# Joined rows of a graph attention layer: places, weights and row turns moved between engines and in time

## The chip, the cores and the metric

The program runs on one core of a Trainium2 chip. The metric is the device time of one launch, in microseconds (us). Engines go by their names in the profile: PE (matrix products, with PEld for its weight loads), DVE, ACT, POOL and SP.

## What is computed

1250 tokens of 512 numbers go through one graph layer. First come an attention over the edges of a graph with four heads and a mixing attention; both are added to the token. The last part is a mixture of 32 experts, two for each token, of 98 places each:

```python
x = x + _L0_gnn_ref(xn, edge_index, ...) + _L0_mix_ref(xn[None], ...)[0]
x = x + _L0_ffn_ref(_layernorm(x, axis=-1)[None], ...)[0]
...
vals, idx = jax.lax.top_k(probs, K)
vals = vals / jnp.clip(vals.sum(-1, keepdims=True), 1e-09)
a = idx.reshape(BTK)
oh = jax.nn.one_hot(a, N, dtype=jnp.int32)
rank = jnp.cumsum(oh, axis=0) - oh
pos = jnp.take_along_axis(rank, a[:, None], axis=1)[:, 0]
keep = pos < C
dest = jnp.where(keep, a * C + pos, N * C)
...
w = vals.reshape(BTK) * keep.astype(x.dtype)
...
y_flat = jnp.where(contrib[:, None] <= 1e-12, x_flat, y_flat)
```

A token that finds no place at either expert keeps its normalized row instead.

## The kernel before

The tokens are ten tiles of 125, and two tiles make a group, so there are five groups, 0 to 4. The program is a chain of stages, each a block with one instruction stream per engine; a block ends when all its streams have ended. Three of them matter here.

**stage_attend** does the four heads, five groups each. For one group PE makes scores of two tiles (L1804), turns them (L1793), makes the next group's queries into bank c, and multiplies by the values (`outs`, L1822: `outs(0)` for the first tile, `outs(1)` for the second). DVE and ACT do the softmax between these (`mask`, `largest`, `weigh`, `low`), and DVE adds the result to the row (`add`, L1699).

In the last head the groups are unrolled, and the class `Join` puts the next part into the same streams while attention still runs. For group g-1, while group g is attended, these steps follow each other:

- `root` and `add_base`: the hidden row is normalized and added to the base, into `j_x` (DVE, with two square roots on ACT).
- `normalize`: `j_x` is layer-normed into `j_row` (DVE, L1223). `copy_row` on ACT makes a second copy of the row, since a token had one row for each of its two experts, each with that expert's weight and the token's number.
- `turn`: PE turns `j_row` into bank c (L1240); ACT copies it out (`copy_turned`, L1247).
- `gate`: PE makes the gate logits from the turned row (L1258).
- `pick`: DVE finds the two best experts and counts the tokens of each (L1266 to L1283). `weigh` on ACT gives the ratio of the two weights.
- `count`: PE counts how many tokens chose each expert earlier (L1298).
- `route`: DVE makes the two weights, reads the ranks out of the bank (L1312), makes places and final weights, and adds the row to `j_x` for tokens without a place (L1331).
- `scatter`: POOL writes the rows of a group to their places in DRAM, four indirect DMAs for a group (L1159).

PE's stream for one group of the last head, in the order in which it is written, is scores, turns, queries, `outs(0)`, `turn(g-1)`, first half of `outs(1)`, `gate(g-1)`, second half of `outs(1)`, `count(g-1)`. DVE's is softmax, `route(g-2)`, `normalize(g-1)`, `add(0)`, `pick(g-1)`, `add(1)`. Each engine takes its stream strictly in this order:

```python
outs(0, range(NT)).then_inc(out_done, 1)
...
    join.turn(pe, g - 1, banks.turn, ident)
pe.wait_ge(prob_t_ready, 2 * nth)
if final and g:
    outs(1, range(NT // 2))
    join.gate(pe, g - 1, banks.logit)
    outs(1, range(NT // 2, NT)).then_inc(out_done, 1)
    join.count(pe, g - 1, banks.rank)
```

**stage_tail** does the same steps for group 4, which has no attention left to run beside, and the `route` and `scatter` of group 3. On SP it issues the first expert weights (`load_first`) and then the stores of `j_x` (`store_acc`).

**stage_experts** runs the 32 experts. For each it loads 98 rows from the places (`e_rows`, L2312, which needs every scatter landed), multiplies twice, scales by the weight that lies in each row, and adds the result to the token's row in DRAM. Weights come through a ring of four.

## Time and profile before

| | us |
|---|---|
| median of 3 runs | 1857.82 |
| the runs | 1857.82, 1858.28, 1850.99 |
| the profiled execution | 1843.84 |
| its span, first to last instruction | 1842.1 |
| busy: PE, PEld | 1628.2, 1340.3 |
| busy: DVE, ACT, POOL | 1035.0, 485.6, 188.1 |

The mean granted clock of TensorE was 0.953 of full speed. A profile is one execution; its span leaves out 1.7 us of the time. An engine's stream is in order, so an instruction that waits holds up all that stands behind it on its engine. In the timeline of an engine a row gives the start, the duration, the operation with its tiles, and in square brackets for how long the engine stood idle before it and who released it. Tiles whose names begin with a_ belong to attention, with j_ to `Join`, with e_ to the experts. Tiles that differ in their buffer number alone are shown under one name.

### The profile page before, as it was taken

How to read it: one execution, taken by the hardware profiler on the slowest of the kernel's cores; microseconds unless marked ns; L12 is line 12 of the kernel's file. 1: busy time of each engine (PE TensorE's matmuls, PEld its weight loads, DVE VectorE, ACT ScalarE, POOL GpSimd, SP SyncE). 2: the span in 40 equal slices, each digit the busy share in tenths (PEclk: the TensorE clock that was granted, in tenths of full speed). 3: DMA queues.
4: the chain of work that ended last, by engine and by line, in shares of the span. 5: the costliest groups of instructions: out<-in, count | busy, mean ns of one | idle time of the engine just before them, and what ended most of it. 6: DMA issues, size and time to landing. Idle time of an engine off the chain costs nothing. (4 is left out here: it accounts for less than half of the span.)

```text
span 1842.1 us, 25716 instructions
## 1 busy us (share of the span) xinstructions
PE 1628.2 (88%) x8978; PEld 1340.3 (73%) x8978; DVE 1035.0 (56%) x2333; ACT 485.6 (26%) x882; POOL 188.1 (10%) x183
## 2 busy tenths in 40 slices
PE   4889668879999889999999999999999883899993
PEld 3777333337888679988889888998898773788882
DVE  7336769985554255645544554555467765455551
ACT  3122100013332021212211221122133322455551
POOL 0800000000000044410000000000100112121121
PEclk8999889988999999999999999999999986899996
DMA  5001540004442143312011210111110217799995
GB/s 154 1 0 35 208 169 18 18 18 172 171 171 92 53 125 95 100 55 88 24 42 47 70 47 30 53 49 36 40 58 27 71 61 268 248 332 329 335 315 129
DMA packets 97809, 200.39 MB, mean 109 GB/s; under 512 B 5757, under 2 KB 8573, under 8 KB 97685
## 3 DMA queue, kind: packets, MB, share of 16 engines
q1 hardware_dynamic: 75758, 150.53, 24.3%
q0 software_dynamic: 8592, 22.45, 5.1%
q10 hardware_dynamic: 13399, 26.64, 4.2%
q8 instruction: 34, 0.56, 0.1%
q14 instruction: 26, 0.21, 0.0%
HBM read 148.94 MB, written 55.77 MB: 111 GB/s over the span
## 5 line engine op out<-in xcount | busy, mean ns | idle before, releaser
L580 PE MATMUL c_acc<-c_src_hot,c_dst_hot 125*128 125x313 bf16 x852 | 146.7, 313 | 53.8 <-DVE c_src_hot L550 38.6
L580 PEld LDWEIGHTS c_acc<-c_src_hot,c_dst_hot 125*128 125x128 bf16 x852 | 66.2, 108 | 134.3 <-DVE c_src_hot L550 103.7
L550 DVE TENSOR_SCALAR c_src_hot<-g_side_no,g_col 125x625 bf16<-125x625 f16 x426 | 137.4, 383 | 0.0
L1583 ACT ACTIVATE a_score<-a_score,a_shift 125x1254 f32<-125x1254 f32 x40 | 53.9, 1348 | 301.6 <-DVE a_shift L1677 301.6
L2427 DVE TENSOR_TENSOR e_down_lo<-e_weights,e_down_hi 128x512 fp32r<-128x512 f32 x128 | 79.9, 687 | 81.9 <-ACT e_down_hi L2374 81.8
L2487 PEld LDWEIGHTS e_mid_bank<-e_rows_t,e_weights 128*128 128x128 f32 x1024 | 122.0, 196 | 3.7 <-ACT e_rows_t L2357 0.2
L2487 PE MATMUL e_mid_bank<-e_rows_t,e_weights 128*128 128x98 f32 x1024 | 121.6, 278 | 0.0
L1781 PE MATMUL a_bank_c<-xnT_hi,a_query_w_hi 128*128 (+1 forms) x320 | 93.6, 293 | 9.0 <-DVE a_query_w_lo L1643 9.0
L1781 PE MATMUL a_bank_c<-xnT_lo,a_query_w_hi 128*128 (+1 forms) x320 | 91.7, 287 | 0.0
L1781 PE MATMUL a_bank_c<-xnT_hi,a_query_w_lo 128*128 (+1 forms) x320 | 91.4, 285 | 0.0
L1822 PE MATMUL a_bank_a<-a_value_hi,a_prob_t_hi 125*125 125x512 f32 x200 | 81.2, 406 | 0.0
L1822 PE MATMUL a_bank_b<-a_value_hi,a_prob_t_hi 125*125 125x512 f32 x200 | 80.4, 402 | 0.0
L1822 PE MATMUL a_bank_b<-a_value_lo,a_prob_t_hi 125*125 125x512 f32 x200 | 79.9, 399 | 0.0
L1822 PE MATMUL a_bank_a<-a_value_lo,a_prob_t_hi 125*125 125x512 f32 x200 | 79.5, 398 | 0.0
L1822 PE MATMUL a_bank_a<-a_value_hi,a_prob_t_lo 125*125 125x512 f32 x200 | 79.4, 397 | 0.0
L1822 PE MATMUL a_bank_b<-a_value_hi,a_prob_t_lo 125*125 125x512 f32 x200 | 79.2, 396 | 0.0
L548 DVE TENSOR_TENSOR c_dst_hot<-g_dst_no,g_code 125x384 bf16<-125x384 f16 x142 | 60.0, 423 | 25.8 <-PE c_acc L580 19.6
L1682 DVE SCALAR_TENSOR_TENSOR a_score<-a_count,a_score 125x1254 f32<-125x1254 uint16 x40 | 59.3, 1484 | 21.9 <-ACT a_score L1583 21.9
L1781 PEld LDWEIGHTS a_bank_c<-xnT_hi,a_query_w_hi 128*128 128x128 f32 x320 | 63.3, 198 | 9.4 <-DVE a_query_w_lo L1643 9.4
L2374 ACT ACTIVATE e_down_hi<-e_weights 128x512 fp32r<-128x512 f32 x128 | 69.8, 619 | 0.0
L1699 DVE SCALAR_TENSOR_TENSOR a_hold<-a_bank_b,a_inv_den,a_hold 125x512 f32<-125x512 f32 x18 | 13.5, 751 | 99.4 <-PE a_bank_b L1822 99.4
L1671 DVE SCALAR_TENSOR_TENSOR a_score<-a_no_edge,row_shift,a_bank_a 125x1254 f32<-125x1254 bf16 x20 | 30.4, 1521 | 66.5 <-PE a_bank_a L1804 66.5
(401 smaller groups left out, 3865.7 us busy)
## 6 DMA issues: line engine op xcount, KB each, us to landing
e_weights<-in_L_ffn_W SPq DMA_DIRECT2D x64, 1024.0 KB, 14.0
a_count<-counts_dram SPq DMA_DIRECT2D x40, 305.2 KB
a_hold<-hidden_dram ACTq DMA_DIRECT2D x18, 500.0 KB
hidden_dram<-a_hold ACTq DMA_DIRECT2D x15, 500.0 KB
slots_in_dram<-c_zero_rows SPq DMA_DIRECT2D x1, 6296.5 KB
e_rows<-slots_in_dram SPq DMA_DIRECT2D x32, 196.8 KB
f_query_raw<-in_L_gnn_Wq SPq DMA_DIRECT2D x4, 1024.0 KB
f_key_raw<-in_L_gnn_Wk SPq DMA_DIRECT2D x4, 1024.0 KB, 8.0
```

Of the source, the lines that this page charges most:

```text
L548: dve.tensor_tensor(dst_hot[:, ring, :, :], edges.dst_no[:, w, :, :], codes, ALU.is_equal)
L550: dve.tensor_scalar(src_hot[:, ring, k, :], edges.side_no[:, :], edges.col[:, bass.ds(r * SUB + k, 1)], None, ALU.is_equal).then_inc(hot_r ...
L580: ins = pe.matmul(acc[w % 2][:, i, 0:cols.stop - cols.start], dst_hot[:, ring, :, k], src_hot[:, ring, k, cols], start=opens and k == 0, s ...
L1583: act.activation(score[t][:, :], score[t][:, :], ACT.Exp, bias=shift[:, t:t + 1], scale=SCALE).then_inc(exp_done, 1)
L1671: dve.scalar_tensor_tensor(score[t][:, :].rearrange("p (b n) -> p b n", b=NB), no_edge[:, :].rearrange("p (b n) -> p b n", b=NB), row_shif ...
L1682: dve.scalar_tensor_tensor(score[t][:, :], count[t][:, :], 1.0, score[t][:, :], ALU.mult, ALU.mult, accum_out=den[:, t:t + 1]).then_inc(we ...
L1699: dve.scalar_tensor_tensor(held[:, t, :], bank[0:TOK, 0, :], inv_den[:, t:t + 1], held[:, t, :], ALU.mult, ALU.add).then_inc(added, 1)
L1781: ins = pe.matmul(half(bank_c, m), query_w[x][:, c, P * m:P * (m + 1)], xnT[y][:, c, bass.ds(g * GRP, GRP)], start=(c == 0 and n == 0), st ...
L1822: ins = pe.matmul(pair[t][0:TOK, 0, :], prob_t[x][:, s, TOK * t:TOK * (t + 1)], value[y][:, s, :], start=(s == 0 and n == 0), stop=(s == N ...
L2374: act.activation(down_t[k % 2][0][:, c, :], down[k][:, c, :], ACT.Copy).then_inc(down_hi, 1)
L2427: ins = dve.tensor_tensor(down_t[k % 2][1][:, c, :], down[k][:, c, :], down_t[k % 2][0][:, c, :].bitcast(F32), ALU.subtract)
L2487: ins = pe.matmul(mid_bank[k % 2][:, CAP * h:CAP * (h + 1)], up[k][:, c, P * h:P * (h + 1)], rows_t[k % 2][:, c, :], start=(c == 0), stop= ...
```

## The change

Places, kept weights and the row for tokens without a place are computed on POOL (`route` in 14 small operations, the new `keep_row` in four of 125x512). DVE keeps three pieces: `pick`, which now makes one-hot rows for all four choices at once, `weights` and `take_rank`. A token has one row with both weights, its first expert's number and its own number; both scatters of a token write the same row, and `copy_row` on ACT goes. In stage_experts DVE picks the weight that counts (`take_share`, three small operations for each expert). The steps come later: `turn(g-1)` stands at the end of group g, and `gate`, `pick`, `count`, `weights` and `take_rank` of a group come one group later. `j_x` has three buffers, and its stores come one group later. The core of the diff:

```diff
             dve.wait_ge(self.scattered[g % 2], 64 * (g // 2))
+            dve.wait_ge(self.acc_ready, g - 1)
         for i in range(2):
-            dve.tensor_scalar(row[0][0:TOK, i, 0:D], x1[:, i, :], self.mean_var[:, 1, i, 0:1], self.rstd[:, 1, i:i + 1],
+            dve.tensor_scalar(row[0:TOK, i, 0:D], x1[:, i, :], self.mean_var[:, 1, i, 0:1], self.rstd[:, 1, i:i + 1],
...
+        hot = self.hot[g % 2]
+        self.link(dve, dve.tensor_tensor(
+            hot[:, :, :], self.expert_no[:, :].unsqueeze(1).to_broadcast([TOK, 2 * TOPK, EXPERTS]),
+            expert[:, :, :].rearrange("p i k -> p (i k)").unsqueeze(2).to_broadcast([TOK, 2 * TOPK, EXPERTS]), ALU.is_equal))
+        by_tile = hot[:, :, :].rearrange("p (i k) e -> p i k e", k=TOPK)
+        dve.tensor_tensor(self.taken[:, 2 * g:2 * g + 2, :], by_tile[:, :, 0, :], by_tile[:, :, 1, :],
+                          ALU.add).then_inc(self.taken_ready, 1)
...
     def count(self, pe, g, rank_bank):
-        pe.wait_ge(self.taken_ready, 4 * (g + 1))
+        pe.wait_ge(self.taken_ready, 3 * (g + 1))
         if g:
...
+    def take_rank(self, dve, g, rank_bank):
+
+        hot, rank = self.hot[g % 2], self.rank[g % 2]
         dve.wait_ge(self.ranked, g + 1)
         for i in range(2):
-            for k in range(TOPK):
...
-                    self.rank_hot[:, :], self.expert_no[:, :], expert[:, i, k:k + 1], rank_bank[:, EXPERTS * i:EXPERTS * (i + 1)],
-                    ALU.is_equal, ALU.mult, accum_out=self.rank[:, i, k:k + 1]))
-        dve.tensor_scalar(self.keep[:, :, :], self.rank[:, :, :], float(CAP), None, ALU.is_lt)
-        self.link(dve, dve.scalar_tensor_tensor(self.dest[:, :, :], expert[:, :, :], float(CAP), self.rank[:, :, :],
-                                                ALU.mult, ALU.add))
+            ins = dve.tensor_tensor(self.rank_hot[:, TOPK * i:TOPK * (i + 1), :], hot[:, TOPK * i:TOPK * (i + 1), :],
...
+                                    rank_bank[:, EXPERTS * i:EXPERTS * (i + 1)].unsqueeze(1).to_broadcast([TOK, TOPK, EXPERTS]),
+                                    ALU.mult)
+        self.link(dve, ins)
+        dve.tensor_reduce(rank[:, :, :].rearrange("p i k -> p (i k)"), self.rank_hot[:, :, :], AX.X, ALU.add).then_inc(self.rank_ready, 1)
...
+    def route(self, pool, g):
+
+        expert, row, weight, rank = self.expert[g % 2], self.row[g % 2], self.weight[g % 2], self.rank[g % 2]
+        pool.wait_ge(self.rank_ready, g + 1)
+        pool.tensor_scalar(self.keep[:, :, :], rank[:, :, :], float(CAP), None, ALU.is_lt)
+        self.follow(pool, pool.tensor_scalar(self.dest[:, :, :], expert[:, :, :], float(CAP), None, ALU.mult))
+        self.follow(pool, pool.tensor_tensor(self.dest[:, :, :], self.dest[:, :, :], rank[:, :, :], ALU.add))
         dump = self.dump[:, 2 * g:2 * g + 2, :]
-        self.link(dve, dve.tensor_tensor(self.dest[:, :, :], self.dest[:, :, :], dump, ALU.subtract))
-        self.link(dve, dve.tensor_tensor(self.dest[:, :, :], self.dest[:, :, :], self.keep[:, :, :], ALU.mult))
-        dve.tensor_tensor(self.place[0:TOK, 2 * g:2 * g + 2, :], self.dest[:, :, :], dump, ALU.add)
-        self.link(dve, dve.tensor_tensor(self.weight[:, :, :], self.weight[:, :, :], self.keep[:, :, :], ALU.mult))
-        self.link(dve, dve.tensor_tensor(self.total[:, :], self.weight[:, :, 0], self.weight[:, :, 1], ALU.add))
-        dve.tensor_scalar(self.none[:, :], self.total[:, :], 1e-12, None, ALU.is_le)
-        self.link(dve, dve.tensor_scalar(self.some[:, :], self.total[:, :], 1e-12, None, ALU.is_gt))
+        self.follow(pool, pool.tensor_tensor(self.dest[:, :, :], self.dest[:, :, :], dump, ALU.subtract))
+        self.follow(pool, pool.tensor_tensor(self.dest[:, :, :], self.dest[:, :, :], self.keep[:, :, :], ALU.mult))
+        self.follow(pool, pool.tensor_tensor(self.dest[:, :, :], self.dest[:, :, :], dump, ALU.add))
+        pool.tensor_copy(self.place[0:TOK, 2 * g:2 * g + 2, :], self.dest[:, :, :])
+        pool.wait_ge(self.weight_ready, g + 1)
+        self.follow(pool, pool.tensor_tensor(self.kept[:, :, :], weight[:, :, :], self.keep[:, :, :], ALU.mult))
+        self.follow(pool, pool.tensor_tensor(self.total[:, :], self.kept[:, :, 0], self.kept[:, :, 1], ALU.add))
+        pool.tensor_scalar(self.none[:, :], self.total[:, :], 1e-12, None, ALU.is_le)
+        self.follow(pool, pool.tensor_scalar(self.some[:, :], self.total[:, :], 1e-12, None, ALU.is_gt))
+        pool.tensor_copy(row[0:TOK, :, D + 2:D + 3], expert[:, :, 0:1])
         for k in range(TOPK):
-            ins = dve.tensor_tensor(row[k][0:TOK, :, D], self.weight[:, :, k], self.some[:, :], ALU.mult)
+            ins = pool.tensor_tensor(row[0:TOK, :, D + k], self.kept[:, :, k], self.some[:, :], ALU.mult)
         ins.then_inc(self.place_ready, 1)
-
+        pool.wait_ge(self.place_ready, g + 1)
...
+    def keep_row(self, pool, g):
+
+        x1, row = self.x1[g % 3], self.row[g % 2]
         for i in range(2):
-            ins = dve.scalar_tensor_tensor(self.x1[g % 2][:, i, :], row[0][0:TOK, i, 0:D], self.none[:, i:i + 1], self.x1[g % 2][:, i, :],
-                                           ALU.mult, ALU.add)
-        ins.then_inc(self.acc_ready, 1)
-        dve.wait_ge(self.acc_ready, g + 1)
+            self.follow(pool, pool.tensor_scalar(self.own[:, :], row[0:TOK, i, 0:D], self.none[:, i:i + 1], None, ALU.mult))
+            self.follow(pool, pool.tensor_tensor(x1[:, i, :], x1[:, i, :], self.own[:, :], ALU.add))
+        pool.sem_inc(self.acc_ready, 1)
+        pool.wait_ge(self.acc_ready, g + 1)
...
-            for g in (last - 1, last):
+            for g in (last - 2, last - 1, last):
                 join.store_acc(sp, g)
 
         @block.gpsimd
         def _(pool):
+            join.scatter(pool, last - 2)
+            join.keep_row(pool, last - 2)
+            join.route(pool, last - 1)
             join.scatter(pool, last - 1)
+            join.keep_row(pool, last - 1)
+            join.route(pool, last)
             join.scatter(pool, last)
+            join.keep_row(pool, last)
...
-            join.copy_row(act, last)
...
-            join.route(dve, last - 1, banks.rank)
+            join.pick(dve, last - 1, banks.logit)
+            join.weights(dve, last - 1)
+            join.take_rank(dve, last - 1, banks.rank)
             join.pick(dve, last, banks.logit)
-            join.route(dve, last, banks.rank)
+            join.weights(dve, last)
+            join.take_rank(dve, last, banks.rank)
 
...
             join.gate(pe, last, banks.logit)
+            join.count(pe, last - 1, banks.rank)
             join.count(pe, last, banks.rank)
...
-                join.scatter(pool, g)
+                join.route(pool, g)
+                if g < NG - 3:
+                    join.scatter(pool, g)
+                    join.keep_row(pool, g)
...
+                        if g >= 2:
+                            join.weigh(act, g - 2)
                         join.copy_turned(act, g - 1, banks.turn)
-                        join.copy_row(act, g - 1)
...
-                        join.route(dve, g - 2, banks.rank)
+                        join.pick(dve, g - 2, banks.logit)
                     join.normalize(dve, g - 1)
...
+                    if g >= 2:
+                        join.weights(dve, g - 2)
+                        join.take_rank(dve, g - 2, banks.rank)
...
+                if final and g >= 2:
+                    join.gate(pe, g - 2, banks.logit)
                 outs(0, range(NT)).then_inc(out_done, 1)
+                pe.wait_ge(prob_t_ready, 2 * nth)
+                if final and last:
+                    outs(1, range(NT // 2))
+                    join.turn(pe, g - 1, banks.turn, ident)
+                    join.count(pe, g - 2, banks.rank)
+                    outs(1, range(NT // 2, NT)).then_inc(out_done, 1)
+                    join.gate(pe, g - 1, banks.logit)
+                    return
+                outs(1, range(NT)).then_inc(out_done, 1)
+                if final and g >= 2:
+                    join.count(pe, g - 2, banks.rank)
                 if final and g:
-                    if not last:
-                        pe.wait_ge(query_ready, 4 * (nth + 1))
+                    pe.wait_ge(query_ready, 4 * (nth + 1))
                     join.turn(pe, g - 1, banks.turn, ident)
-                pe.wait_ge(prob_t_ready, 2 * nth)
-                if final and g:
-                    outs(1, range(NT // 2))
-                    join.gate(pe, g - 1, banks.logit)
-                    outs(1, range(NT // 2, NT)).then_inc(out_done, 1)
-                    join.count(pe, g - 1, banks.rank)
-                else:
-                    outs(1, range(NT)).then_inc(out_done, 1)
...
+                    dve.wait_ge(share_ready, e)
+                for n, match in enumerate((ALU.is_equal, ALU.not_equal)):
+                    ins = dve.scalar_tensor_tensor(shares[:, n:n + 1], rows[k][:, D + 2:D + 3], expert_no[:, bass.ds(e, 1)],
+                                                   rows[k][:, D + n:D + n + 1], match, ALU.mult)
+                ins.then_inc(shares_ready, 1)
+                dve.wait_ge(shares_ready, e + 1)
+                if k >= 2 or not isinstance(i, int) or i > 0:
+                    dve.wait_ge(out_ready, e - 1)
+                dve.tensor_tensor(share[:, k:k + 1], shares[:, 0:1], shares[:, 1:2], ALU.add).then_inc(share_ready, 1)
```

PE in group 3 of the last head; a_bank_a and a_bank_b hold the two tiles, j_row_0_7783 is the row of group 2. Before, the end of `outs(0)` and the start of `outs(1)`:

```order
L1822 MATMUL a_bank_a<-a_value_lo,a_prob_t_hi 125x512
L1822 MATMUL a_bank_a<-a_value_hi,a_prob_t_lo 125x512
L1240 MATMUL a_bank_c<-ident,j_row_0_7783 128x125 x8
L1822 MATMUL a_bank_b<-a_value_hi,a_prob_t_hi 125x512
L1822 MATMUL a_bank_b<-a_value_lo,a_prob_t_hi 125x512
L1822 MATMUL a_bank_b<-a_value_hi,a_prob_t_lo 125x512
```

After, the end of `outs(1)` and the next group's scores; j_row_7784 is the row of group 2:

```order
L1863 MATMUL a_bank_b<-a_value_hi,a_prob_t_hi 125x512
L1863 MATMUL a_bank_b<-a_value_lo,a_prob_t_hi 125x512
L1863 MATMUL a_bank_b<-a_value_hi,a_prob_t_lo 125x512
L1309 MATMUL a_bank_b<-j_taken,j_before 125x32
L1310 MATMUL a_bank_b<-j_earlier,j_ones 125x32
L1309 MATMUL a_bank_b<-j_taken,j_before 125x32
L1310 MATMUL a_bank_b<-j_earlier,j_ones 125x32
L1236 MATMUL a_bank_c<-ident,j_row_7784 128x125 x8
L1846 MATMUL a_bank_a<-xnT_hi,a_query_t_hi 125x418 x3
```

The row turn has moved from between the two tiles to behind the group's last product and the counts.

DVE at the end of group 3, from the last of `pick` or the first tile's statistics to the next group's first square root (query_fold is a buffer that holds the group's rows there). Before:

```order
L1283 TENSOR_TENSOR j_earlier<-j_earlier,j_taken 125x32
L1279 TENSOR_SCALAR j_hot<-j_expert_no,j_expert_7804 125x32
L1280 SCALAR_TENSOR_TENSOR j_taken<-j_expert_no,j_expert_7804,j_hot 125x32
L1283 TENSOR_TENSOR j_earlier<-j_earlier,j_taken 125x32
L1699 SCALAR_TENSOR_TENSOR query_fold<-a_bank_b,a_inv_den,query_fold 125x512
L1705 BN_STATS hidden_stats<-query_fold 125x6
L1666 TENSOR_SCALAR a_no_edge<-a_count 125x1254
L1194 BN_AGGR j_mean_var<-hidden_stats 125x2 x2
L1179 TENSOR_SCALAR j_root_in<-j_mean_var 125x2
L1181 RECIPROCAL j_rstd<-j_deviation 125x2
```

After; j_ratio is what `weigh` gave, j_hot the one-hot rows, j_rank the ranks:

```order
L1743 BN_STATS hidden_stats<-query_fold 125x6
L1737 SCALAR_TENSOR_TENSOR query_fold<-a_bank_b,a_inv_den,query_fold 125x512
L1743 BN_STATS hidden_stats<-query_fold 125x6
L1294 TENSOR_SCALAR j_ratio_sum<-j_ratio_7808 125x2
L1295 RECIPROCAL j_weight_7817<-j_ratio_sum 125x2
L1296 TENSOR_TENSOR j_weight_7817<-j_ratio_7808,j_weight_7817 125x2
L1318 TENSOR_TENSOR j_rank_hot<-j_hot_7810,a_bank_b 125x64 x2
L1322 TENSOR_REDUCE j_rank_7815<-j_rank_hot 125x4
L1704 TENSOR_SCALAR a_no_edge<-a_count 125x1254
L1197 BN_AGGR j_mean_var<-hidden_stats 125x2 x2
L1182 TENSOR_SCALAR j_root_in<-j_mean_var 125x2
L1184 RECIPROCAL j_rstd<-j_deviation 125x2
```

`pick` no longer stands ahead of the second add; five rows of `weights` and `take_rank` stand behind it, ahead of the next square root.

POOL at the border of stage_attend and stage_tail (the two branches). Before:

```order
L1159 DMA slots_in_dram<-j_row_0_7783,j_place 5696x514
L1159 DMA slots_in_dram<-j_row_1_7784,j_place 5696x514
L1397 UNCONDITIONAL_BRANCH
L1350 UNCONDITIONAL_BRANCH
L1151 IOTA j_row_0_7785 128x2
L1151 IOTA j_row_1_7786 128x2
L1159 DMA slots_in_dram<-j_row_0_7785,j_place 5696x514
L1159 DMA slots_in_dram<-j_row_1_7786,j_place 5696x514
L1159 DMA slots_in_dram<-j_row_0_7785,j_place 5696x514
```

After:

```order
L1348 TENSOR_TENSOR j_row_7784<-j_kept,j_some 125x2 x2
L1432 UNCONDITIONAL_BRANCH
L1375 UNCONDITIONAL_BRANCH
L1155 IOTA j_row_7784 128x2
L1162 DMA slots_in_dram<-j_row_7784,j_place 5696x516 x4
L1356 TENSOR_SCALAR j_own<-j_row_7784,j_none 125x512
L1357 TENSOR_TENSOR j_x_2_7783<-j_x_2_7783,j_own 125x512
L1356 TENSOR_SCALAR j_own<-j_row_7784,j_none 125x512
L1357 TENSOR_TENSOR j_x_2_7783<-j_x_2_7783,j_own 125x512
L1333 TENSOR_SCALAR j_keep<-j_rank_7815 125x4
L1334 TENSOR_SCALAR j_dest<-j_expert_7805 125x4
```

Group 2's scatter and `keep_row`, and group 3's `route`, now stand on POOL in stage_tail ahead of the scatters of groups 3 and 4.

## Rows read from the trace of the kernel before

**Rows 1.** waits of PE from 1320 to 1640 us: us in total, times, longest.

```profile
PE a_bank_c L1240 <- DVE j_row L1223: 24.0, 5, 10.4
```

**Rows 2.** timeline of PE, row turns and a gate: start, us, what, [idle before].

```profile
1431.45 1.90 PE L1240 MATMUL a_bank_c<-ident,j_row 125*128 125x125 f32 x8 [5.15 <-DVE j_row L1223]
...
1522.24 1.08 PE L1240 MATMUL a_bank_c<-ident,j_row 125*128 125x125 f32 x8 [3.07 <-DVE j_row L1223]
...
1526.66 1.83 PE L1258 MATMUL a_bank_a<-j_gate_w,j_row_t 128*125 128x32 f32 x16
...
1542.68 1.93 PE L1240 MATMUL a_bank_c<-ident,j_row 125*128 125x125 f32 x8 [10.44 <-DVE j_row L1223]
```

**Rows 3.** timeline of PE: first scores of groups 1 to 4, last group's count.

```profile
1358.60 0.74 PE L1804 MATMUL a_bank_a<-xnT_hi,a_query_t_hi 128*125 128x418 f32 x3
...
1397.48 0.82 PE L1804 MATMUL a_bank_a<-xnT_hi,a_query_t_hi 128*125 128x418 f32 x3
...
1443.07 0.82 PE L1804 MATMUL a_bank_a<-xnT_hi,a_query_t_hi 128*125 128x418 f32 x3
...
1487.94 0.82 PE L1804 MATMUL a_bank_a<-xnT_hi,a_query_t_hi 128*125 128x418 f32 x3
...
1531.88 0.18 PE L1298 MATMUL a_bank_b<-j_taken,j_before 125*125 125x32 bf16 x1
```

**Rows 4.** timeline of DVE and PE, start of group 3.

```profile
1445.33 0.17 DVE L1179 TENSOR_SCALAR j_root_in<-j_mean_var 125x2 f32<-125x2 f32 x1
...
1450.32 1.52 DVE L1671 SCALAR_TENSOR_TENSOR a_score<-a_no_edge,row_shift,a_bank_a 125x1254 f32<-125x1254 bf16 x1 [0.69 <-PE a_bank_a L1804]
...
1455.02 1.47 DVE L1682 SCALAR_TENSOR_TENSOR a_score<-a_count,a_score 125x1254 f32<-125x1254 uint16 x1 [1.10 <-ACT a_score L1583]
...
1456.99 1.25 PE L1793 MATMUL a_bank_a<-ident,a_score 125*125 125x125 f32 x10
```

**Rows 5.** timeline of POOL, the nearest elementwise rows.

```profile
1.26 0.29 POOL L354 TENSOR_SCALAR_AFFINE_SELECT ident<-ident 128x128 f32<-128x128 f32 x1 [0.24 <-POOL ident L352]
...
659.69 0.78 POOL L1524 TENSOR_SCALAR a_base_row<-a_base_row,mixed_norm 125x512 f32<-125x512 f32 x1 [6.14 <-DMA a_x_row<-in_x]
...
660.55 1.30 POOL L1526 TENSOR_TENSOR a_base_row<-a_base_row,a_vec 125x512 f32<-125x512 f32 x1
```

**Rows 6.** line L1765 (ns min/median/max), a two-input DVE operation.

```profile
L1765 DVE TENSOR_TENSOR a_value_lo<-a_value_sum,a_value_hi x40: 691/693/1827, 662.2 to 1323.6; 125x512 fp32r<-125x512 f32 x40
```

**Rows 7.** timeline of DVE and PE in the tail.

```profile
1533.96 0.25 DVE L1194 BATCH_NORM_AGGREGATE j_mean_var<-hidden_stats 125x2 f32<-125x6 f32 x2 [0.33 <-PEq L1397]
...
1541.62 1.00 DVE L1223 TENSOR_SCALAR j_row<-j_x,j_mean_var,j_rstd 125x512 f32<-125x512 f32 x2
...
1545.72 1.41 DVE L1331 SCALAR_TENSOR_TENSOR j_x<-j_row,j_none,j_x 125x512 f32<-125x512 f32 x2
...
1549.37 0.23 DVE L1266 COPY j_logit<-a_bank_a 125x64 f32<-125x64 f32 x1 [2.25 <-PE a_bank_a L1258]
...
1552.32 0.29 PE L1298 MATMUL a_bank_b<-j_taken,j_before 125*125 125x32 bf16 x1 [3.05 <-DVE j_earlier L1283]
...
1552.97 0.25 DVE L1312 SCALAR_TENSOR_TENSOR j_rank_hot<-j_expert_no,j_expert,a_bank_b 125x32 f32<-125x32 f32 x1
```

**Rows 8.** timeline of POOL and SP in the tail; landing of one scatter.

```profile
1546.59 1.40 POOL L1159 DMA_INDIRECT slots_in_dram<-j_row,j_place  x1 [12.43 <-issue]
...
1550.83 0.96 POOL L1159 DMA_INDIRECT slots_in_dram<-j_row,j_place  x1 [0.31 <-issue]
...
1556.53 1.41 POOL L1159 DMA_INDIRECT slots_in_dram<-j_row,j_place  x1 [4.49 <-issue]
...
1567.79 1.63 SPq L2312 DMA_DIRECT2D e_rows<-slots_in_dram  x4
...
DMA to landing us min/median/max: 6.8/7.2/7.5
```

**Rows 9.** expert stage: busy us of PE, PEld, DVE, ACT, POOL; clock; DMA share.

```profile
1580.00:1807.00 227.00, 226.66 (x1528) 190.42 (x1528) 126.11 (x312) 120.62 (x272) 45.63 (x30) 1.00 0.99 310
```

138 lines of the change are left out of this document (78 added, 60 removed).

## The prediction

> **What bounds the kernel now.** The change touches the last attention head, the tail and, a little, the experts, so I read those three. First the waits of PE from 1320 to 1640 us: one cause leads, the turn of `j_row`, for which PE waits 24.0 us in five places [rows 1]. The timeline says where: 5.15 us in group 2, 3.07 in the last group, 10.44 in the tail [rows 2]; the other two, together 5.3, lie in groups 1 and 3. In the first four PE stands in the middle of a group behind a row that DVE has not normalized yet. The starts of the groups give the price with all that follows such a stop [rows 3]: group 1, which hardly waits, takes 1397.48 - 1358.60 = 38.88 us, group 2 45.59, group 3 44.87. Group 2 is 6.7 over group 1 though it waits only 5.15: its row turn itself took 1.90, against 1.08 in the last group [rows 2], as at a lower granted clock, so work after a stop is dearer too. Then the tail: from its first DVE row at 1533.96 [rows 7] to the load of the first expert's rows at 1567.79 [rows 8] it is one chain of 33.8 us, with little else to do. Last the experts: PE is busy 226.66 of 227 us there at full clock, and the DMA engines 0.99 [rows 9], so a later start of the experts is a later end, one for one.
>
> **What the head gains.** The turn moves behind the group's last product. In group 2 the row was ready 1431.45 - 1397.48 = 34.0 us after the group's start. Without its stop the group ends at about 38.5, and the turn, some 0.6 long, then stands at about 37.9. `pick` takes the place of `route` ahead of `normalize`: 3.6 us, from the copy at 1549.37 to the rank read at 1552.97, for 4.5, from the end of the row write at 1542.6 to the end of the row pair at 1547.1 [rows 7]. So the row is not later; I count the stop as gone, with about 4 us to spare. In group 1 0.34 goes too (it is in the 24.0), so a clean group is 38.54. Saved: 45.59 - 38.54 = 7.05 and 44.87 - 38.54 = 6.33, the last group's 3.07, and 0.34: 16.8. In the last group the turn stands in the middle of `outs(1)`. Half of `outs(1)` lies between the end of the old turn, 1523.3, and the gate at 1526.66 [rows 2], 3.3 us, more than the 3.07 waited. The last gate, 1.83 [rows 2], moves behind the group's last product, beside DVE's last add: another -1.8.
>
> **What the head pays.** POOL's row steps run beside DVE. A two-input DVE operation of 125x512 takes 693 ns at its middle and 1827 at its worst [rows 6], so beside other work it can lose up to 1.1. POOL's `keep_row` falls beside a few such operations of groups 3 and 4: 0 to 2.6, I take +1.3. At a group's start DVE gets `weights` and `take_rank`, about 1.3 us, ahead of the next square root, which stood 2.3 us after the scores' start [rows 3, 4]. It comes to about 3.7. Behind it stand root and base add, and then the softmax of the new group, where DVE waited 0.69 for the scores [rows 4]; and `weigh(0)` ended at 1456.49, 0.5 ahead of PE's turn [rows 4]. PE's turn of 0.6 also puts the scores that much later. These three, 1.8 together, hold the 1.3, if only just: no cost. If they do not, PE stops at each of three group starts (a rival below).
>
> **The end of the head.** Before, 2.1 us lie between the last count at 1531.88 [rows 3] and the tail's first DVE row at 1533.96. Now the block also waits for `weights` and `take_rank(2)`, 1.3, and for `route(2)` on POOL. No row shows POOL on 125x4. `route` has nine linked steps, each of which waits for the one before, and five that are not linked. Below, a step at DVE's price, 0.2 (0.17 to 0.25 with its gap [rows 4, 7]), gives 2.1. Above, the one short POOL operation with a wait for its own engine, 0.29 after 0.24 [rows 5], gives 0.53 per linked step, 5.5 with the others. The gap of the linked pair of 125x512 is only 0.08 (0.78 at 659.69, the next at 660.55 [rows 5]), with a short duration like the 0.29 under it that is 0.3 a link; I take 3.0 for the whole, nearest to this pair, since it is the same kind of link. With 0.1 for a semaphore: +4.4.
>
> **The tail, step by step, from its start.** The scatter of group 2 now begins here, at +0.4. Four issues and the landing took from 1546.59 to 1550.83 + 7.5 [rows 8], 11.7, so its rows have landed at 12.1. `normalize(4)` writes into the same buffer and waits for that; before, it wrote at 1541.62, 7.7 after the tail's start [rows 7]. So the row is there at 12.1 + 1.0 = 13.1. From the turn to the logits 6.7 (1542.68 [rows 2] to 1549.37 [rows 7]): 19.8. `count(3)` now stands on PE behind `turn(4)` and `gate(4)`, so `take_rank(3)` waits for both though its own inputs are old: 0.65 from count to rank read (1552.32 to 1552.97 [rows 7]) gives 20.4, and three small DVE steps for itself, 0.8 by the 0.25 of such rows, 21.2, with 0.1 for a semaphore. From here POOL is the chain. `route(3)` 3.0: 24.3. After 0.3, the four issues of `scatter(3)`, 5.2 by the distance from 1546.59 to 1550.83 + 0.96 [rows 8]: 29.8. `keep_row(3)`: DVE did it in 1.41 [rows 7]; POOL needs two products of 0.78 and two sums of 1.30 with 0.08 between [rows 5], 4.5, and it stands ahead of `route(4)`: 34.3. `route(4)` 3.0: 37.3. After 0.3, from the first issue to the load of the experts' rows 11.3, as before (1556.53 to 1567.79 [rows 8]): 48.9, against 33.8. The tail is longer by 15.1. Here POOL takes the time that PE gave back in the head. `keep_row(4)` ends at about 47, under the landing. One more store of `j_x` stands on SP's queue ahead of the row loads: 0 to 2, I take +1.0.
>
> The price of `keep_row` has a rule beside it. The Trainium skill (GPSIMD Engine Reference, "Engine selection") says that POOL is about two times slower than DVE for elementwise operations with two inputs, which speaks against this move; by it the pair would be 2 x 1.41 = 2.8, not 4.5, and the sum 1.7 lower. The rows speak for the higher price, since one fused DVE operation becomes two on POOL, which the rule does not count.
>
> **Experts.** `take_share` adds three small steps for each expert on DVE, about 0.6, and ACT loses one. DVE is busy 126.11 of 227 there [rows 9], PE all the time: no cost, 0 to 1 for the first expert.
>
> **The sum.** -16.8 - 1.8 + 1.3 + 4.4 + 15.1 + 1.0 = +3.2 on the profiled execution of 1843.84: 1847. The profiled execution lay 14 us under the median of the runs, 1857.82; I give the time at the median's level, **1861**.
>
> **Rivals.** *Slower A: POOL's small steps are dear.* `route` enters three times, at the head's end and twice in the tail. At 5.5 it adds 3 x 2.5 = 7.5: 1868. It decides from about 5.0 per `route`, where +3.2 becomes +9.3. For it: the only short linked row on POOL [rows 5]. Against: the 0.08 between linked rows. Chance 0.18. *Slower B: the stop moves to the group's start.* If `root` and the turned copy come too late at the three group starts, PE waits about 1 us each and runs on at the lower clock; group 2 paid 1.9 over its wait of 5.15, so some 3 x 2.9 = 9: 1870. It decides when the lateness exceeds the margins of 1.8. Chance 0.09. *Faster C: POOL is cheap and the tail short.* `route` at 2.1 gives -2.7, `keep_row` no contention -1.3, the store 0 instead of 1.0, landings of 6.8 rather than 7.5 -1.4, some gain in the wait at the tail's start -1: about -7.4, 1853 or 1854, which is still within 0.5%. To be faster by more the tail must gain some 12 us; if `scatter(2)` and `scatter(3)` did not hold the chain (the landing hidden, 4.4, and the four issues, 5.2), that would be 1851 by itself and 1844 with C. Against: both waits are in the code. Chance 0.12. *The change does not do what it says:* the stops could stay, if `normalize` waits for `keep_row` and the landings of the group before it. These begin with the group and end some 17 us into it (the issues, landing and `keep_row` above), while the row is written at 34; by that they are long done. The time would be 1861 + 16.8 = 1878. Chance 0.03.
>
> **How the numbers follow.** 0.5% (9 us) is about what a measurement of this kernel can tell from no change: 1848.5 to 1867.1. The forecast with its own spread is 0.58, from 1853 to 1867. A, B and the last rival hold 0.30, of which about 0.02 stays under 1867; C holds 0.12, a little of it within. So faster 0.11, same 0.61, slower 0.28. The range reaches into A and B above and into C below: 1849 to 1873.
>
> **What would show it.** In the trace after: no wait of PE for `j_row` in groups 2 to 4, and group lengths near 38.5 to 39; PE's wait for the row in the tail starts earlier and is longer, and DVE's row write in the tail waits for a DMA; PE's counts of groups 3 and 4 behind the gate; POOL a closed chain from `route(3)` to the last scatter; `route` 2 to 5.5 us, `keep_row` 4.5; the first load of expert rows about 49 us after the tail's first row. The prediction is wrong if the group starts show new stops, if a linked POOL step is far from 0.3, or if the experts do not start with the last landing.

## The result

| | before | after |
|---|---|---|
| median of 20 runs, us | 1852.89 | 1860.63 |
| ratio after to before, 95% interval | | 1.0052, 1.0039 to 1.0066 |
| the profiled execution's span, us | 1842.1 | 1859.7 |
| mean granted clock in it | 0.953 | 0.943 |

The kernel became slower by half a percent: 9.6 us by the ratio, 7.7 between the medians. One run of the kernel before, at 4109 us, stands outside all the others; the ratio leaves it out. The predicted time was 1861.0. That it came so close is in part luck: the three runs that stood ahead of the prediction gave a median of 1857.82 for the kernel before, 4.9 too high, and the change cost 7.7 where the sum said 3.2. The two errors nearly cancel.

The two spans differ by 17.6, more than the medians. The profile says where the rest comes from: the first score product of the last head starts at 1323.0 before and at 1330.0 after. Of the stages ahead of it the change touches only the width of the rows that fill the places with zeros; changed_again below shows that this start moves from execution to execution. From there on the two executions differ by 10.7, which the interval (7.2 to 12.2 us) holds. The sections below count from that start only.

The table gives four stretches of every kernel that was run, but for forms, which serves for one price alone. They are taken from the starts of rows in the timelines, of one execution each: the head (from the first score product of the last head to the end of its last attention product), the head's end (to the tail's first DVE row), the tail (to the first load of experts' rows), and from that load to the experts' first product.

| kernel | head | its end | tail | load | ratio to before |
|---|---|---|---|---|---|
| before | 208.9 | 2.1 | 33.8 | 6.4 | 1 |
| changed | 192.7 | 10.0 | 53.7 | 6.9 | 1.0052 |
| changed_again | 192.5 | 10.0 | 53.2 | 6.7 | 1.0063 |
| keep_dve | 192.7 | 10.0 | 47.2 | 2.7 | 0.9996 |
| route2_tail | 192.8 | 3.1 | 58.1 | 6.7 | 1.0034 |
| row3 | 192.9 | 10.0 | 50.9 | 6.8 | 1.0042 |
| count3_first | 191.6 | 10.0 | 50.2 | 6.8 | 1.0038 |
| turn_mid | 193.8 | 10.0 | 53.4 | 6.8 | 1.0073 |
| route_dve | 197.2 | 6.8 | 45.7 | 2.8 | 1.0015 |
| gate_last | 189.6 | 10.0 | 54.0 | 6.7 | 1.0040 |
| best | 189.3 | 3.1 | 39.5 | 7.0 | 0.9943 |
| best2 | 189.3 | 3.1 | 34.1 | 12.1 | 0.9911 |

Each ratio is against runs of the kernel before on the same chip; the intervals are 0.0013 to 0.0020 to either side. So the runs do not tell apart two kernels whose ratios lie less than about 0.0025 (4.6 us) from each other, and for the small edits below only the stretches speak. Five kernels of the table have the changed kernel's head as it is, or all of it but `route(2)` (changed_again, keep_dve, route2_tail, row3, count3_first); theirs takes 191.6 to 192.9, so about 1 us of it is from execution to execution.

### The profile page after: what moved, and what is told of

It is laid out like the page before. It is cut to its first block and busy times, and to the rows that moved or that the text cites. A ratio compares the mean times of both kernels' runs of the same rounds, so it can differ in the third digit from the quotient of the medians.

```text
span 1859.7 us, 25897 instructions
## 1 busy us (share of the span) xinstructions
PE 1632.4 (88%) x8978; PEld 1344.9 (72%) x8978; DVE 1029.7 (55%) x2329; ACT 476.3 (26%) x845; POOL 232.2 (12%) x267
## 5 line engine op out<-in xcount | busy, mean ns | idle before, releaser
L580 PE MATMUL c_acc<-c_src_hot,c_dst_hot 125*128 125x313 bf16 x852 | 146.5, 313 | 53.7 <-DVE c_src_hot L550 38.7
L548 DVE TENSOR_TENSOR c_dst_hot<-g_dst_no,g_code 125x384 bf16<-125x384 f16 x142 | 59.5, 419 | 25.7 <-PE c_acc L580 19.8
```

Of the source, the lines that this page charges most:

```text
L548: dve.tensor_tensor(dst_hot[:, ring, :, :], edges.dst_no[:, w, :, :], codes, ALU.is_equal)
L580: ins = pe.matmul(acc[w % 2][:, i, 0:cols.stop - cols.start], dst_hot[:, ring, :, k], src_hot[:, ring, k, cols], start=opens and k == 0, s ...
```

## The profile after

**The head is as short as forecast.** The waits of PE from 1320 to 1660 us, to be held against [rows 1]:

```profile
PE a_bank_c L1236 <- DVE j_row L1227: 21.9, 1, 21.9
```

Of the five waits for `j_row` only the tail's is left. The starts of the groups, against [rows 3], with two gates and the wait ahead of one of them:

```profile
1365.55 0.74 PE L1846 MATMUL a_bank_a<-xnT_hi,a_query_t_hi 128*125 128x418 f32 x3
...
1401.88 0.82 PE L1846 MATMUL a_bank_a<-xnT_hi,a_query_t_hi 128*125 128x418 f32 x3
...
1440.26 0.81 PE L1846 MATMUL a_bank_a<-xnT_hi,a_query_t_hi 128*125 128x418 f32 x3
...
1478.61 0.82 PE L1846 MATMUL a_bank_a<-xnT_hi,a_query_t_hi 128*125 128x418 f32 x3
...
1499.38 2.43 PE L1833 MATMUL a_bank_b<-ident,a_score 125*125 125x125 f32 x10 [5.60 <-DVE a_score L1720]
...
1501.61 3.41 PE L1254 MATMUL a_bank_a<-j_gate_w,j_row_t 128*125 128x32 f32 x16
...
1522.64 1.83 PE L1254 MATMUL a_bank_a<-j_gate_w,j_row_t 128*125 128x32 f32 x16
```

Groups 1 to 3 take 36.33, 38.38 and 38.35 us (1401.88 - 1365.55, and so on), against 38.88, 45.59 and 44.87. Group 1 is shorter by 2.55, mostly for its gate, which now comes one group later. The last group gave nothing, though its stop of 3.07 is gone: 44.0 from 1478.61 to the last product's end at 1522.64, as before. The gate that now follows PE's wait of 5.60 for the softmax took 3.41 us; the one at the end took 1.83. Busy times of PE, PEld, DVE, ACT and POOL in the stretches of these two gates and of what follows the first, then the granted clock, the DMA share and GB/s:

```profile
1501.60:1504.90 3.30, 3.30 (x19) 3.30 (x17) 1.52 (x2) 2.76 (x4) 0.00 (x0) 0.50 0.21 76
...
1504.90:1509.00 4.10, 4.10 (x11) 3.21 (x11) 3.64 (x18) 0.00 (x0) 0.00 (x0) 0.50 0.00 0
...
1522.60:1524.40 1.80, 1.80 (x17) 1.72 (x15) 1.51 (x3) 0.00 (x0) 0.00 (x0) 1.00 0.00 0
```

The granted clock was 0.50 (1.2 GHz) under the first gate and on the products behind it, and 1.00 (2.4 GHz) under the last: the first gate stands where PE comes out of a wait.

**The head's end.** POOL and DVE between the last rank and the tail:

```profile
1525.53 0.22 POOL L1333 TENSOR_SCALAR j_keep<-j_rank 125x4 f32<-125x4 f32 x1 [27.63 <-DVE j_rank L1322]
...
1528.47 0.35 POOL L1348 TENSOR_TENSOR j_row<-j_kept,j_some 125x2 f32<-125x2 f32 x2
...
1532.62 0.14 POOL L1155 IOTA j_row<- 128x2 int32 x1 [3.81 <-POOLq L1432]
...
1532.65 0.25 DVE L1197 BATCH_NORM_AGGREGATE j_mean_var<-hidden_stats 125x2 f32<-125x6 f32 x2 [7.29 <-PEq L1432]
```

`route(2)` takes 3.3 us, from 1525.53 to 1528.82. Then POOL's next row starts 3.81 later, put down to its own sequencer, and DVE, idle for 7.29, starts with it. In [rows 7] this border cost DVE 0.33. The lines of the two block ends (L1432 ends stage_attend, L1366 stage_tail) show what POOL does there, one instruction named DRAIN (its duration in ns, then its start in us):

```profile
L1432 POOLq DRAIN  x1: 3337/3337/3337, 1529.0 to 1529.0; - x1
...
L1366 POOLq DRAIN  x1: 1031/1031/1031, 1585.0 to 1585.0; - x1
```

It is 3.34 of the 3.81 here, and 1.03 of the 1.59 at the tail's end below.

**The tail.** First DVE and PE, against [rows 7]:

```profile
1538.87 0.79 DVE L1182 TENSOR_SCALAR j_root_in<-j_mean_var 125x2 f32<-125x2 f32 x1
...
1540.53 1.13 DVE L1187 TENSOR_SCALAR j_scratch<-j_scratch 125x2 f32<-125x2 f32 x1
...
1545.31 1.00 DVE L1227 TENSOR_SCALAR j_row<-j_x,j_mean_var,j_rstd 125x512 f32<-125x512 f32 x2 [3.46 <-DMA slots_in_dram<-j_row,j_place]
...
1546.37 1.93 PE L1236 MATMUL a_bank_c<-ident,j_row 125*128 125x125 f32 x8 [21.90 <-DVE j_row L1227]
...
1553.40 0.35 DVE L1318 TENSOR_TENSOR j_rank_hot<-j_hot,a_bank_b 125x64 f32<-125x64 f32 x2 [3.38 <-PE a_bank_b L1310]
```

The row write waits 3.46 for group 2's landing, and the rank read 3.38 for PE's count, as forecast. But two small DVE rows ahead of it take 0.79 and 1.13 where such rows take 0.17 [rows 4]; POOL runs `keep_row(2)` beside them, its product beside the first and its sum beside the second. Then POOL, SP and the experts' first product, against [rows 8]:

```profile
1554.24 0.22 POOL L1333 TENSOR_SCALAR j_keep<-j_rank 125x4 f32<-125x4 f32 x1 [9.60 <-DVE j_rank L1322]
...
1563.47 1.58 POOL L1356 TENSOR_SCALAR j_own<-j_row,j_none 125x512 f32<-125x512 f32 x1
...
1568.14 1.26 POOL L1357 TENSOR_TENSOR j_x<-j_x,j_own 125x512 f32<-125x512 f32 x1
...
1577.74 0.96 POOL L1162 DMA_INDIRECT slots_in_dram<-j_row,j_place  x1 [0.30 <-issue]
...
1578.73 1.59 POOL L1356 TENSOR_SCALAR j_own<-j_row,j_none 125x512 f32<-125x512 f32 x1
...
1583.41 1.26 POOL L1357 TENSOR_TENSOR j_x<-j_x,j_own 125x512 f32<-125x512 f32 x1
...
1586.26 0.16 POOL L2385 IOTA e_expert_no<- 98x32 f32 x1 [1.59 <-POOLq L1366]
...
1586.31 3.67 SPq L2363 DMA_DIRECT2D e_rows<-slots_in_dram  x4
...
1593.17 1.57 PE L2549 MATMUL e_turn_bank<-ident,e_rows 98*128 98x98 f32 x8 [6.28 <-DMA e_rows<-slots_in_dram]
```

From 1554.24 on POOL does not stop. `route(3)` takes 3.4 us, `scatter(3)` up to 1563.42, `keep_row(3)` 5.93 (1563.47 to 1569.40), and the last scatter is issued at 1578.70. `keep_row(4)` ends at 1584.67, and only 1.59 later does the next block begin, with the load of the rows at its head. The landing of the last scatter, in the view of its tile:

```profile
DMA to landing us min/median/max: 2.7/2.8/3.0
```

It had landed by 1580.7. The last weights had landed by 1562.6, 11 us ahead of this scatter; in [rows 8] a scatter took 6.8 to 7.5 beside them. So not the landing but `keep_row(4)` set the end.

## The experiments

**Who does keep_row in the tail (keep_dve).**

```diff
+        dve.wait_ge(self.place_ready, g + 1)
+        for i in range(2):
+            ins = dve.scalar_tensor_tensor(x1[:, i, :], row[0:TOK, i, 0:D], self.none[g % 2][:, i:i + 1], x1[:, i, :],
+                                           ALU.mult, ALU.add)
...
             join.scatter(pool, last - 1)
-            join.keep_row(pool, last - 1)
             join.route(pool, last)
             join.scatter(pool, last)
-            join.keep_row(pool, last)
...
             join.take_rank(dve, last, banks.rank)
+            join.keep_row_dve(dve, last - 1)
+            join.keep_row_dve(dve, last)
```

> Undoes one part: in the tail keep_row of groups 3 and 4 is DVE's two fused row operations again, behind take_rank(4). In the changed kernel the tail took 53.7 us from its first DVE row to the load of the experts' rows; keep_row(3) stood 5.9 us between scatter(3) and route(4) on POOL, and after the last scatter's last issue came keep_row(4) with 6.0 and the block's end 1.6 later. Theory (keep_row is on the path twice): keep_row(3) gives 5.9, and the end goes from 7.6 after the last issue to about 5.7 (POOL's end of block in the kernel before), so -7.8: tail about 46, kernel 0.4% faster than the changed one, close to the kernel before. Rival (the landing covers keep_row(4), as the prediction had it): -4.5 to -5.9. Rival (DVE's stores become the end): 0 to -3.

```profile
1566.27 0.96 POOL L1162 DMA_INDIRECT slots_in_dram<-j_row,j_place  x1 [0.30 <-issue]
...
1573.47 0.16 POOL L2394 IOTA e_expert_no<- 98x32 f32 x1 [6.24 <-POOLq L1375]
...
1576.24 1.59 PE L2558 MATMUL e_turn_bank<-ident,e_rows 98*128 98x98 f32 x8 [2.15 <-DMA e_rows<-slots_in_dram]
```

The timeline of POOL and PE in keep_dve: the last scatter is issued at 1567.23, and POOL's block ends 6.24 later, much as in the kernel before, where 6.0 lie between the last issue's end (1560.79 + 0.96) and the load at 1567.79. The tail is 47.2, -6.4, where the theory said -7.8: the first issue of each scatter took 1.58 and 1.59 for 1.10, and the block's end came 0.5 later than the 5.7 taken. That end is not a fixed price of POOL's, as the expectation has it. It follows the landing of the last scatter, in the kernel before, in keep_dve and in route_dve:

```profile
DMA to landing us min/median/max: 5.8/6.2/6.4
...
DMA to landing us min/median/max: 5.2/5.7/6.4
...
DMA to landing us min/median/max: 4.9/4.9/8.8
```

In route_dve, with the longest landing, POOL's block ends 8.64 behind the last issue. So with `keep_row(4)` gone the landing sets the end again, as the prediction had it.

What none of the expectations held is the last line: PE waits 2.15 for the experts' rows, not 6.28. The last store of `j_x` (500 KB) is now issued some 11 us ahead of the row loads instead of 1.3, and the load takes 2.7, not 6.9. Both together are -10.6, and the ratios say -0.56%, 10.4 us. So `keep_row` of groups 3 and 4 on POOL, with the store that waits for it, is what makes the changed kernel slower: without it the ratio is 0.9996, no change from the kernel before.

**The end of POOL's block (route2_tail).**

```diff
+            join.route(pool, last - 2)
             join.scatter(pool, last - 2)
...
-            for g in range(NG - 2):
+            for g in range(NG - 3):
                 join.route(pool, g)
-                if g < NG - 3:
-                    join.scatter(pool, g)
-                    join.keep_row(pool, g)
+                join.scatter(pool, g)
+                join.keep_row(pool, g)
```

> Moves route(2) from the end of the head to the start of the tail on POOL, nothing else. In the changed kernel 10.0 us lie between the last product of the head and the tail's first DVE row: about 2.7 DVE's last add and rank, 3.3 route(2), and 3.8 in which POOL alone ends its block. Theory (POOL's end of block costs 3.3 where POOL is the last to come): head's end 10.0 to about 3.2, the tail's first scatter 3.4 later and with it the row write, net -3.4. Rival (the 3.8 is no matter of POOL, the block ends as late without it): net 0 or +3.

```profile
1520.42 0.22 POOL L1333 TENSOR_SCALAR j_keep<-j_rank 125x4 f32<-125x4 f32 x1 [27.64 <-POOLq L1433]
...
1524.38 0.86 POOL L1348 TENSOR_TENSOR j_row<-j_kept,j_some 125x2 f32<-125x2 f32 x2
...
L1433 POOLq DRAIN  x1: 3337/3337/3337, 1493.1 to 1493.1; - x1
```

The head's end falls from 10.0 to 3.1, by the 3.3 of `route(2)` and 3.7 more. So the 3.81 belongs to POOL's ending its block last. `route(2)` itself takes 4.8 in the tail's first stretch (1520.42 to 1525.24), where DVE works beside it, against 3.3 alone; that, and its place ahead of `scatter(2)`, makes the tail 4.4 longer. Net -2.6 up to the experts' first product; the ratios say -0.18%, which is within their spread. The theory holds in the stretches, a little smaller.

The DRAIN of 3.34 is still there, at 1493.1, where attention has 24 us left to run beside it, and costs nothing. It now stands behind `keep_row(1)`, with rows of 125x512 like those of `keep_row(4)`, behind which it takes 1.03 in the changed kernel. So what POOL did last is not what makes it 3.34 in this block and 1.03 in the tail's; what does, no run shows.

**The row's buffer (row3).**

```diff
-        self.base_in = [late("j_base_in", [TOK, 2, D]), raw[0:TOK, 2:4, :]]
+        last_row = late("j_row2", [P, 2, ROW])
+        self.base_in = [last_row[0:TOK, :, 0:D], raw[0:TOK, 2:4, :]]
...
-        if g >= 2:
+        if 2 <= g < NG - 1:
             dve.wait_ge(self.scattered[g % 2], 64 * (g // 2))
```

> Gives group 4's row a buffer of its own (the room of the first base rows, 64 bytes larger), so normalize(4) waits neither for scatter(2)'s landing nor for keep_row(2). Theory: the row is written 7.7 us after the tail's start instead of 12.7, and everything behind it comes that much earlier: DVE's wait of 3.46 and what keep_row(2) slowed are gone, tail 53.7 to about 49, -4.9. Rival (the chain goes over POOL, whose scatter(2) and keep_row(2) take 11 us anyway): -1 or less.

```profile
1541.25 0.80 DVE L1185 TENSOR_SCALAR j_root_in<-j_mean_var 125x2 f32<-125x2 f32 x1
...
1542.91 1.14 DVE L1190 TENSOR_SCALAR j_scratch<-j_scratch 125x2 f32<-125x2 f32 x1
...
1544.28 1.69 DVE L1230 TENSOR_SCALAR j_row<-j_x,j_mean_var,j_rstd 125x512 f32<-125x512 f32 x2
...
1542.76 1.26 POOL L1360 TENSOR_TENSOR j_x<-j_x,j_own 125x512 f32<-125x512 f32 x1
```

The wait is gone, but the row is written at 10.9 after the tail's start, not at 8.7: the tail is 2.7 shorter, a little over half of the theory. The timeline of DVE and POOL shows the rest: three DVE rows take 0.80, 1.14 and 1.69 where 0.17, 0.17 and 1.00 are their times [rows 4, 7], together 2.3 more. They stand beside the product, the sum and the product of `keep_row(2)`, and the second of them ends at 1544.05, as POOL's sum does (1542.76 + 1.26 = 1544.02). The wait for the landing had hidden this slowing of DVE beside POOL; that POOL is its cause is read from the times and was not tested by itself.

**The order on PE (count3_first).**

```diff
             join.turn(pe, last, banks.turn, ident)
+            join.count(pe, last - 1, banks.rank)
             join.gate(pe, last, banks.logit)
-            join.count(pe, last - 1, banks.rank)
```

> In the tail PE makes count(3) ahead of gate(4) instead of behind it, nothing else. Theory: take_rank(3), which ended 21.4 us after the tail's start, ends at about 18, since pick(3) had been ready at 15.9; route(3) and all of POOL behind it move by -3.3, tail 53.7 to about 50.4. Rival (pick(4) and count(4) come later and hold route(4)): -1 to 0.

Tail 50.2, -3.4, as the theory says: the 3.38 that DVE waited for the rank. The ratios say -0.14%, within their spread. In this execution the gain does not last: from the experts' first product to the end it takes 271.0, against 266.6 in the changed kernel and 266.4 to 268.2 in the others, and no run shows why.

**The place of the turn (turn_mid).**

```diff
                 outs(0, range(NT)).then_inc(out_done, 1)
+                if final and g:
+                    if not last:
+                        pe.wait_ge(query_ready, 4 * (nth + 1))
+                    join.turn(pe, g - 1, banks.turn, ident)
                 pe.wait_ge(prob_t_ready, 2 * nth)
```

> Undoes one part: PE's row turn stands again between the two tiles' products, all else as changed. In the changed kernel DVE ends the row 31.2 us after group 2's start (34.0 before), and PE ends the first tile's products at 30.4, since a gate stands ahead of them. Theory (the late turn gives the head its gain): the stops come back whole, groups 2 and 3 at about 45, head longer by 13 to 15. Rival (route and keep_row off DVE give most of it, the row is simply earlier): a stop of about 1 us in groups 2 and 3 and none in the last, with slower products behind it, head longer by 2 to 6.

```profile
1439.68 1.04 PE L1236 MATMUL a_bank_c<-ident,j_row 125*128 125x125 f32 x8 [0.79 <-DVE j_row L1227]
...
1479.08 1.05 PE L1236 MATMUL a_bank_c<-ident,j_row 125*128 125x125 f32 x8 [0.77 <-DVE j_row L1227]
```

PE's turns in groups 2 and 3 wait 0.79 and 0.77; in group 2 it was 5.15 [rows 2]. Groups 1 to 3 take 36.93, 39.34 and 39.38, together 2.6 more than as changed, and the last takes 42.58, 1.4 less, so the head is 1.2 longer. The theory fails: taken back alone, the late turn costs about one us of the 16.2. The row comes earlier, its write ends 31.1 us after group 2's start for 33.8, since DVE does less ahead of it, and PE comes later to the turn, at 30.5 for 28.8, since a gate stands ahead of the products.

**Route back on DVE, the turn late (route_dve).**

```diff
                         join.take_rank(dve, g - 2, banks.rank)
+                        join.route(dve, g - 2)
+                        join.keep_row_dve(dve, g - 2)
```

> Undoes the other part: route (its 14 operations) and keep_row (two fused ones) are on DVE again, behind take_rank of the same group, with the turn left late. Theory (the late turn alone would move the stop to the group's start): DVE gets about 4.3 us ahead of the next group's square root where it had 0.4 us to spare, PE waits 3 to 4 in front of the first turn of groups 3 and 4, head longer by 8 to 12; but the tail loses POOL's chain, about 53.7 to 45, and POOL's end of block is gone from the head's end, 10.0 to 7.6. Net about -5 against the changed kernel. Rival (the softmax of the group start hides it): head as it is, net about -12.

```profile
PE a_bank_a L1840 <- DVE a_score L1725: 5.5, 2, 2.8
...
1449.05 1.36 PE L1840 MATMUL a_bank_a<-ident,a_score 125*125 125x125 f32 x10 [2.82 <-DVE a_score L1725]
```

The waits of PE, and the first turn of group 3: the stop moves to the start of the last two groups, 2.82 and 2.70 us, as rival B of the prediction had it for the changed kernel. The head is 4.5 longer, half of what was expected, and the tail 7.9 shorter. Moving `route` and `keep_row` to POOL thus earns 4.5 in the head and loses more behind it: the ratio is 1.0015 here and 1.0052 with POOL.

With turn_mid this says what the head's gain is owed to. In group 3 the row is ready 34.3 after the group's start here, as late as before, and PE does not wait for it, since the turn stands behind the group's last product: that is the prediction's reason, and it holds. In turn_mid the row is early, and PE hardly waits though the turn stands where it stood. So either piece alone removes most of the stops for `j_row`; no run takes back both, nor the gates and picks that come one group later.

**The gate behind the wait (gate_last).**

```diff
+                if final and last:
+                    outs(0, range(NT // 2))
+                    join.gate(pe, g - 2, banks.logit)
+                    outs(0, range(NT // 2, NT)).then_inc(out_done, 1)
```

> In the last group gate(2) stands in the middle of the first tile's products instead of right behind PE's wait for the softmax, where it took 3.22 us in place of 1.67. Theory (the gate is slow since PE runs at the lower granted clock behind that wait): last group 44.05 to about 42.5, -1.5. Rival (what runs at that place is slow whatever it is): 0, within what can be told.

```profile
1501.79 1.83 PE L1254 MATMUL a_bank_a<-j_gate_w,j_row_t 128*125 128x32 f32 x16
```

The gate takes 1.83 in place of 3.41 and the last group 40.6 in place of 44.0: the head is 3.1 shorter, twice the theory, since the products run faster as well. Here PE comes out of its wait at 1495.29 with the products first, and the granted clock is 1.00 from 1501.7 on at the latest, 6.4 us later; in the changed kernel, with the gate first, it was still 0.50 up to 1509.0, 9.6 us behind the wait's end at 1499.38. The ratios say -0.12%, within their spread.

**The form of POOL's product (forms).**

```diff
+            form = (0, 0, g - 2 + 2 * i if g >= 2 else 0)[2]
...
+            elif form == 1:
+                ins = pool.tensor_scalar(self.own[:, :], row[0:TOK, i, 0:D], self.none[:, i:i + 1], 0.0, ALU.mult, ALU.add)
...
+            elif form == 3:
+                ins = pool.tensor_scalar(self.own[:, :], row[0:TOK, i, 0:D], self.none[:, i:i + 1], self.none[:, i:i + 1], ALU.mult, ALU.mult)
```

> A look at one price: keep_row's product of 125x512 on POOL took 1.56 to 1.58 us in the changed kernel where a product with two scalars took 0.78 in the kernel before. In the tail the six products take five forms: group 2 as changed, and from j_x; group 3 with a second scalar operation (add 0.0), and with two scalars from memory; group 4 from j_x, and from j_own onto itself. For tokens without a place the row that is added is another one in some forms; all else is computed as before. Theory (one scalar operation alone takes POOL's slow way): the two forms with two scalars 0.78, the others 1.56. Rival (it is the source, a row of 516 that isn't packed as the others): those from j_x and j_own 0.78, the others 1.56. Rival (writing to another tile than the one read): only the last one 0.78.

```profile
1530.40 1.58 POOL L1358 TENSOR_SCALAR j_own<-j_row,j_none 125x512 f32<-125x512 f32 x1
...
1533.43 1.56 POOL L1362 TENSOR_SCALAR j_own<-j_x,j_none 125x512 f32<-125x512 f32 x1
...
1555.81 0.70 POOL L1360 TENSOR_SCALAR j_own<-j_row,j_none 125x512 f32<-125x512 f32 x1
...
1557.98 0.77 POOL L1364 TENSOR_SCALAR j_own<-j_row,j_none 125x512 f32<-125x512 f32 x1
...
1572.45 1.57 POOL L1366 TENSOR_SCALAR j_own<-j_own,j_none 125x512 f32<-125x512 f32 x1
```

In the order of the rows: as changed, from `j_x`, with 0.0 added, with two scalars from memory, and onto itself. With a second scalar operation the product takes 0.70 or 0.77, without one 1.56 to 1.58, whatever the source and the target. The theory holds: the operation that does more takes half the time.

**All together (best, best2), and the changed kernel once more.** best joins the edits above, with `keep_row` of groups 2 to 4 on DVE; best2 has `route` of groups 3 and 4 there as well:

```diff
             join.take_rank(dve, last, banks.rank)
+            join.route(dve, last)
+            join.keep_row_dve(dve, last - 1)
+            join.keep_row_dve(dve, last)
```

> Puts together what the single edits showed: the head as changed, route(2) at the tail's start, a buffer of its own for group 4's row, count(3) ahead of gate(4), gate(2) in the middle of the first tile's products, keep_row of groups 2 to 4 on DVE, and POOL's product in keep_row with a second scalar operation. Theory (the tail is one chain over POOL, and the parts add up): head's end 10.0 to 3.0, the last scatter's last issue 31 us after the tail's start in place of 46, the experts' first product about 20 us earlier; about 27 us under the changed kernel, 1.0% under the kernel before. Rival (the weight loads hold the landings and the experts' start, which now come while they run): half of that, level with the kernel before.

> As best, with route of groups 3 and 4 on DVE too, so that POOL only scatters in the tail. Theory (POOL's 3.3 us for route against DVE's 2.8, and a wait between the engines less): 3 us under best. Rival (the last landing under the weight loads sets the end): the same as best.

> The changed kernel itself beside the two, for the drift of the part ahead of the last head, which no edit touches: it began 7.0 us later in the profiled execution of the changed kernel than in that of the kernel before, and at 1322 to 1336 us in the others. Theory (that is from run to run): head and tail as before, 192.7 and 53.7, another start of the head, and a ratio of 1.005. Rival (the change delays the start): the head starts at 1330 again.

best is at 0.9943 (0.9927 to 0.9959) and best2 at 0.9911 (0.9896 to 0.9926): both faster than the kernel before. For best that is between its theory (1.0% under) and its rival (level). The head and its end add up, 192.3 together in place of 202.7, as route2_tail and gate_last had said apart; but the experts' first product comes 14 us earlier after the tail's start (46.5 for 60.5), not 20. best2 says why, by POOL and PE in its tail and by what its DMA engines move from 1553 to 1565:

```profile
1546.36 0.96 POOL L1165 DMA_INDIRECT slots_in_dram<-j_row,j_place  x1 [0.30 <-issue]
...
1553.19 0.16 POOL L2403 IOTA e_expert_no<- 98x32 f32 x1 [5.87 <-POOLq L1378]
...
1565.32 1.40 PE L2567 MATMUL e_turn_bank<-ident,e_rows 98*128 98x98 f32 x7 [11.51 <-DMA e_rows<-slots_in_dram]
...
DMA packets 1057, 2.05 MB, mean 171 GB/s; under 512 B 58, under 2 KB 58, under 8 KB 1057
...
e_rows<-slots_in_dram SPq DMA_DIRECT2D x4, 197.5 KB
```

Its tail is 34.1, but PE then waits 11.51 for the rows. Their load begins at 1553.24, 1.1 us behind the issue of the last store of `j_x`. The last weights landed at 1553.5, so they are not what it waits beside: of the 2.05 MB 0.79 are rows, and the 1.26 that are left can only be the stores, 500 KB each, which go at about 130 GB/s when they go alone. In best it is the same, with the weights in by 1555.0 and the load at 1562.46. From the tail's start to the first product best and best2 take 46.5 and 46.1: the theory for best2 fails, and its rival holds in its number, with the stores for a cause in place of the landing. That best2 is still 5 us faster in the medians, these two profiles do not explain.

In changed_again the head starts at 1325.2, and all behind it is as in the first profile, to 0.5 us in each stretch. In the profiles of all kernels the head starts between 1321.8 and 1335.9, and from that start on they differ from the kernel before by what their ratios say, to 4 us each and to 0.7 in the mean of the eleven. So the 7 us are from execution to execution.

## Why the prediction was right, and where it was not

- *The head, -16.8 - 1.8 + 1.3 = -17.3.* Measured -16.2. Groups 2 and 3 fell by 7.2 and 6.5 where 7.05 and 6.33 were said. The rest came to its size with the help of luck. Group 1 fell by 2.55 where 0.34 was said, since its gate moved one group on; the sum had taken that gate's 1.8 off the last group. The last group's 3.07 did not come, for another gate went behind its wait for the softmax and ran slowly. And the +1.3 for POOL beside DVE is not to be seen in groups 2 and 3. The reason given, the late turn, is half of it: route_dve bears it out, but turn_mid shows that the early row and the gate ahead of the products would have done nearly as much, and the prediction had the row "not later" where it came 2.6 earlier.
- *The head's end, +4.4.* Measured +7.9. `route` was well sized (3.3 for 3.0); the term that is missing is POOL's end of block. The prediction gave the border 0.1 for a semaphore; it cost 3.8 when POOL came last, 3.34 of it one DRAIN.
- *The tail up to route(3), 24.3.* Measured 25.0 (`route(3)` ended at 1557.68). The row at 13.1 was at 13.7, the rank at 21.2 was at 21.4. These steps held.
- *keep_row, 4.5.* Measured 5.9. The product was priced by the row of 0.78 [rows 5], which has two scalar operations; this one has one, and forms shows 1.57 for it. The rule of the Trainium skill (GPSIMD Engine Reference, "Engine selection"), a factor of about two for operations with two inputs, gave 2.8 as an estimate. Like for like the rows agree with it: POOL's sum takes 1.26, DVE's two-input operation 0.69 [rows 6]. For the whole step, 5.9 to 1.41, the factor is four, since one fused operation of DVE's became a product and a sum, as the prediction argued.
- *The end of the tail, 48.9.* Measured 53.7. The step "`keep_row(4)` ends at about 47, under the landing" failed from both sides: it ended at 52.0, with 1.6 for the block's end behind it, and the landing took 2.8, not 7.5, with the weights in by 1562.6. The prediction named this as a sign of being wrong: the experts did not start with the last landing. In keep_dve, without `keep_row` there, they did.
- *The store, +1.0.* From the load to the first product 6.9 after against 6.4 before, so 0.5. keep_dve shows that 4.1 of the 6.9 could have been saved, which the sum did not see, as the kernel before paid a like price: while it waited for the rows, from 1567.8 to 1574.5, its DMA engines moved 1.36 MB, 0.79 of rows and the rest, with the weights in by 1565.0, of its own last stores.
- *The sum.* -16.2 + 7.9 + 19.8 + 0.5, and -1.3 in the experts, give +10.7 in the profiles, for +3.2. Rival A (small steps dear) did not come, and rival B did not either, as forecast. With 0.52% the time lies at the border between "within 0.5%" and "slower"; the terms missed behind the head all lay on POOL, at the head's end and in the tail, on the slower side, and the baseline of 1857.82 hid them in the number.

## What to carry to other kernels

A step moved to an idle engine is free only while that engine is not last at a block's border: ask where the moved work stands in the stage that has nothing left to run beside, and leave it on the faster engine there. In this tail `keep_row` stood on the chain twice, ahead of `route(4)` and behind the last scatter, and with it the store that the next block's loads then waited beside. So moves that gain in a loop may have to be undone in its tail; best did that, and only then was the change a gain. When a reordering removes a wait, undo the pieces one by one before naming the cause; here two pieces did the same work, and the late turn, taken back alone, was worth one us of sixteen.

## What the runs showed that was not expected

- POOL's product of 125x512 with one scalar operation takes 1.56 to 1.58 us, with two 0.70 to 0.77.
- Small rows of POOL (125x4) take 0.19 to 0.23 and 0.28 a link, about 1.4 times DVE's (0.16, 0.20 a link in route_dve).
- Small DVE rows of 0.17 took 0.79 beside POOL's product of 125x512 and 1.13 beside its sum, and the row write of 1.00 took 1.69 beside the product.
- The end of stage_attend cost 3.8 us when POOL came to it last, and that of stage_tail 1.6 behind `keep_row`, against 0.3 to 0.5 at the end of stage_attend when DVE came last. Behind scatters POOL ended stage_tail 5.9 to 8.6 us after the last issue, and more where the scatter landed later.
- A scatter landed in 2.7 to 3.0 us with the other queues quiet, in 4.9 to 8.8 beside the stores of `j_x` (keep_dve, route_dve), and in 6.8 to 7.5 beside the weight loads.
- The first rows of the experts came 2.7 us after the load began when the stores were done, 6.9 behind one store, and 12.1 (best2) with most of three ahead of them.
